# Gathers of embedding rows issued in pairs, with a wait for each preceding pair

## The diff under test

`fetch_a` waits, ahead of its third, fifth and seventh gather of a tile, until all earlier gathers of that tile have landed. `fetch_b` does so ahead of its third and last gather. A gather adds 16 to its slot's semaphore when it has landed; `rows_a(c - 2)` and `rows_b(c - 2)` are the counts that earlier chunks left in that semaphore.

```diff
@@ fetch_a
                 if c >= 2:
                     pool.wait_ge(a_summed, n - ROW_RING + 1)
                 for i in range(SUMMED[c], NA):
+                    if i > SUMMED[c] and (i - SUMMED[c]) % 2 == 0:
+                        pool.wait_ge(rows_a_in[n % ROW_RING], rows_a(c - 2) + 16 * (i - SUMMED[c]))
                     pool.indirect_dma_start(rows[:, n % ROW_RING, i, :], None, gathered[i],
                                             bass.IndirectOffsetOnAxis(ap=idc[:, n, i:i + 1], axis=0)
                                             ).then_inc(rows_a_in[n % ROW_RING], 16)
@@ fetch_b
                 if c >= 2:
                     pool.wait_ge(b_summed, n - ROW_RING + 1)
                 for i in range(NA, NL):
+                    if i == NL - 1:
+                        pool.wait_ge(rows_b_in[n % ROW_RING], rows_b(c - 2) + 16 * (NB - 1))
                     pool.indirect_dma_start(rows[:, n % ROW_RING, i, :], None, gathered[i],
                                             bass.IndirectOffsetOnAxis(ap=idc[:, n, i:i + 1], axis=0)
                                             ).then_inc(rows_b_in[n % ROW_RING], 16)
```

## What the kernel has to compute

```python
e = jnp.stack([tbl_0[ids[:, 0]], ..., tbl_38[ids[:, 38]]], axis=1)   # (2048, 39, 64)
s = jnp.sum(e, axis=-1)
z = s[:, _ROW] * s[:, _COL]            # 741 pairs, _ROW < _COL
h = jnp.concatenate([z, dense_ctx], axis=1)                          # (2048, 757)
h = jnp.maximum(h @ W_top1 + b_top1, 0.0)                            # 512
h = jnp.maximum(h @ W_top2 + b_top2, 0.0)                            # 256
y = h @ W_top3                                                       # (2048, 1)
```

## Where the time went without the edit

| what | us |
|---|---|
| time, median of 3 runs | 199.25 (195.01 to 207.3) |
| time of the profiled execution | 197.34 |
| its span in the profile | 195.5 |
| TensorE (PE) busy | 168.6 (86%) |
| VectorE (DVE) busy | 144.7 (74%) |
| GpSimd (POOL) busy | 121.0 (62%) |
| ScalarE (ACT) busy | 81.2 (42%) |

### Its profile

How to read it: one execution, slowest core, us unless ns; L and a number is a source line. 1 busy time by engine, 2 the same in 40 slices (tenths; PEclk the granted TensorE clock), 3 DMA queues, 4 the chain that set the end, 5 groups by cost and what they waited for, 6 DMA issues and landing times.

```text
span 195.5 us, 4360 instructions
## 1 busy us (share of the span) xinstructions
PE 168.6 (86%) x1646; PEld 110.7 (57%) x1659; DVE 144.7 (74%) x384; ACT 81.2 (42%) x144; POOL 121.0 (62%) x124
## 2 busy tenths in 40 slices
PE   0287879579997799989979969999989999999993
PEld 0244333124772267747767645587767657777882
DVE  1305648999797999999988949998889992936140
ACT  0075768998106851265213501543141053544223
POOL 6778787878777877777777878777777820000000
PEclk9999999957999579999999999999999999999999
DMA  6999999982899999987999995111698100000000
GB/s 213 410 325 307 367 403 383 412 338 50 286 402 390 389 329 355 387 331 210 342 392 307 211 365 184 27 24 28 173 235 310 31 17 2 2 3 0 0 0 0
DMA packets 13558, 43.70 MB, mean 223 GB/s; under 512 B 3217, under 2 KB 4257, under 8 KB 13409
## 3 DMA queue, kind: packets, MB, share of 16 engines
q1 hardware_dynamic: 9392, 39.42, 56.1%
q0 software_dynamic: 3712, 3.81, 8.1%
q10 hardware_dynamic: 432, 0.19, 0.4%
HBM read 43.14 MB, written 0.27 MB: 222 GB/s over the span
## 4 chain that ended last, share of the span: by engine, by line
PE 58%; DMA 24%; DVE 10%; ACT 3%; issue 2%; ACTq 0%; another core or an unknown queue 0%; SPq 0%; DVEq 0%
PE ph L1226 10%; DMA mid_hots<-shelf_scratch 9%; PE ph L1230 8%; PE ph L1227 8%; DMA stage<-early 7%; DMA stage<-middle 5%; PE g L1165 4%; PE ph L1246 4%; PE ph L1250 4%; PE ph L1247 4%; DMA bc<-bconst 3%; PE s L1205 3%; PE g L1119 3%; PE g L1140 3%; DVE picked L563 2%
## 5 line engine op out<-in xcount | busy, mean ns | idle before, releaser
L429 POOL DMA_INDIRECT rows<-tab,idc x68 | 70.0, 1029 | 21.6 <-issue 20.1
L438 POOL DMA_INDIRECT rows<-tab,idc x48 | 48.5, 1009 | 14.6 <-issue 14.6
L1226 PE MATMUL ph<-z_hi,w_hi 126*128 126x512 f32 (+1 forms) x96 | 41.8, 436 | 0.0
L1230 PE MATMUL ph<-z_lo,w_hi 126*128 126x512 f32 (+1 forms) x96 | 37.7, 393 | 0.0
L1227 PE MATMUL ph<-z_hi,w_lo 126*128 126x512 f32 (+1 forms) x96 | 37.6, 392 | 0.0
L536 DVE TENSOR_SCALAR hots<-hots,fc 125x2048 bf16<-125x2048 bf16 x28 | 20.8, 752 | 7.9 <-ACT hots L876 7.9
L563 DVE SCALAR_TENSOR_TENSOR picked<-slot_b,fc,g 128x512 bf16<-128x512 bf16 x28 | 20.3, 740 | 6.7 <-PE g L1140 4.9
L933 ACT ACTIVATE h_hi<-ph 128x512 fp32r<-128x512 f32 x16 | 9.6, 599 | 31.9 <-PE ph L1230 31.2
L1226 PEld LDWEIGHTS ph<-z_hi,w_hi 126*128 126x128 f32 (+1 forms) x96 | 18.1, 188 | 7.0 <-issue 3.8
L927 ACT CAST z_hi<-z 126x512 fp32r<-126x512 f32 (+1 forms) x24 | 14.8, 621 | 16.0 <-DVE z L616 15.8
L616 DVE TENSOR_TENSOR z<-factors,s 126x512 f32<-126x512 f32 (+1 forms) x24 | 15.8, 680 | 7.0 <-ACT factors L916 6.1
(11 more groups left out here) (88 smaller groups left out, 239.1 us busy)
## 6 DMA issues: line engine op xcount, KB each, us to landing
stage<-middle SPq DMA_DIRECT2D x17, 800.0 KB
hots<-shelf_scratch SPq DMA_DIRECT2D x17, 512.0 KB, 10.7
stage<-early SPq DMA_DIRECT2D x3, 768.0 KB
stage<-middle SPq DMA_DIRECT2D x3, 750.0 KB
stage<-early SPq DMA_DIRECT2D x3, 640.0 KB
rows<-tab,idc POOLq DMA_INDIRECT x116, 5.8
slot_b<-slot_scratch SPq DMA_DIRECT2D x8, 224.0 KB, 12.1
stage<-early SPq DMA_DIRECT2D x3, 512.0 KB
```

Source lines behind the costliest of these rows:

```text
L429: pool.indirect_dma_start(rows[:, n % ROW_RING, i, :], None, gathered[i], bass.IndirectOffsetOnAxis(ap=idc[:, n, i:i + 1], axis=0)).then_i ...
L438: pool.indirect_dma_start(rows[:, n % ROW_RING, i, :], None, gathered[i], bass.IndirectOffsetOnAxis(ap=idc[:, n, i:i + 1], axis=0)).then_i ...
L1226: pe.matmul(ph[m][:, :], hi, z_hi[0:n, zi, :], start=(k == 0), stop=False)
L1230: mm = pe.matmul(ph[m][:, :], hi, z_lo[0:n, zi, :], start=False, stop=(k == KCH - 1))
```

## Measured

Run time went up by 49.2%.

The changed kernel takes 291.71 us (median of 10 runs, 290.32 to 294.61), the kernel before 199.16 us in the runs beside it. The ratio is 1.492, with a 95% interval of 1.482 to 1.503: slower by half.

A forecast was written before the change was run, and what follows sets the result against it. The prediction took GpSimd to become the bottleneck: 40 waits at 2.25 us add 90 us, so the last gather starts at 247 us, lands at 250 and leaves 25 us, a 275 us span, about 277 us timed, range 240 to 325 us.

The forecast's parts named there:

- The mechanism: GpSimd's one chain of gathers: 40 stops until the gather just issued has landed add 90 us and make GpSimd the bottleneck.
- the count of 40: Waits on GpSimd: 24 among the middle fields' gathers plus one for each of 16 tiles of the large fields.
- the price of a wait: Each GpSimd wait costs landing time, estimated 3.5 us, less the 1.25 us that pass anyway: 2.25 us.
- The stretch from the start of the last gather to the end: End of the span: last gather starts at 247 us, lands at 250, leaves 25 us of work.
- The forecast that landing would get shorter: Gather landing, median 5.8 us before, estimated at 3.5 us with fewer gathers in flight and other transfers spread out.
- the second reason: Gather landing: two gathers in flight instead of about five, one of two grounds for the estimate of 3.5 us.
- The strongest way to the other side: GpSimd's pairs land within about 1.5 us, waits cost some 10 us, free 11 us cover them; 200 us, within 2%: 0.02.
- VectorE did wait at nearly every sum: VectorE, whose order is fixed, waits for GpSimd at nearly every sum of gathered rows; no size given.

## Afterwards

### Why the prediction was right

- Main cause: GpSimd became the bottleneck, because it issues all 116 gathers in one sequence and now stops 40 times in it until the gather issued just before has landed. That took the kernel from 199.16 to 291.71 us. The profile puts 125.9 us of idle time before those 40 gathers, 12.0 us of which (0.30 us each) stand before any gather. The 113.9 us that are left, less 3.9 us by which GpSimd's busy time was shorter, are 110.0 us; the last gather starts at 266.7 us in place of 156.8 us, 109.9 us later.
- That it is landing and not the stop as such that costs was shown by two runs. With all 40 waits kept but pointed at rows gathered a chunk earlier, the kernel took 199.43 us beside 198.25 us of the kernel before. With the 40 waits asking only for the first gather of the preceding pair, 1.25 us earlier in issue, the last gather came forward by 46 us and the time was 252.9 us. With the waits of the three large fields alone, 16 of the 40, it was 235.29 us.
- The forecast was 277 us within 240 to 325 us; 291.71 us was measured. The mechanism (GpSimd's one chain, lengthened by each wait), the count of 40 and the direction held. The step that was too small is the price of a wait: 2.25 us forecast (landing 3.5 us less the 1.25 us that pass anyway), 113.9/40 = 2.85 us measured. Of the 0.6 us, 0.26 us is a term that was left out, the time from landing to GpSimd's next start: landing of the second gather ends at 5.64 + 6.01 = 11.65 us, the third starts at 11.91 us. The rest is landing time, some 3.8 us on average (2.85 + 1.25 - 0.26) in place of 3.5. Over 40 waits that is 24 us, less the 3.9 us by which GpSimd was busy for a shorter time: the last gather started at 266.7 us, with 247 us forecast. The 3.5 us was a judgement between the 2.4 and the 5.8 us read in the kernel before, and a single price for all waits; in fact 21 waits left GpSimd idle for 1.7 to 2.0 us and 19 for 2.4 to 8.0 us. That one price came as near to their mean as it did is in part luck.
- The stretch from the start of the last gather to the end was forecast at 28 us (3 us to land, 25 us of the last chunk's work) and measured at 25.4 us. Before, 38.7 us lay there, since the rows were there some 11 us before VectorE came to sum them. So the span grows by 109.9 - 13.3 = 96.6 us, which is 292.1 - 195.5.
- The forecast that landing would get shorter held: the median over the whole span went from 5.8 to 2.8 us. Of the two reasons given for it, other transfers spread over a longer run and two gathers in flight in place of about five, only the first is borne out. With 20 of 43.7 MB of the other transfers left out, and all waits kept, the median between 65 and 110 us fell from 4.2 to 2.5 us, and the time to 267.61 us. Against the second reason speak the traces, though no run tests it alone: beside little other traffic gathers issued back to back in the kernel before land in 2.5 us in the median (122 to 141 us), as pairs do after, and beside heavy traffic pairs still need 5.7 us where back-to-back gathers needed 6.1 us (4 to 40 us). The Trainium skill, "DMA: Bandwidth & Descriptors", section "SWDGE vs HWDGE vs iDMA", says that each DMA engine takes turns between the queues that GpSimd's and the other issuers' transfers feed; the run with fewer other transfers is consistent with it, as a gather landed sooner when the other queues carried less (2.5 us in place of 4.2 us), but no run shows the turns themselves.
- The strongest way to the other side, a pair landing within 1.5 us of its last start so that the waits fit into the 11 us that were free at the end, did not come about: late in the run (240 to 264 us), with the DMA engines busy for 0.11 of the time, a gather still needs 2.4 us from its start. The Trainium skill, "DMA: Bandwidth & Descriptors", section "Anatomy of one DMA — SWDGE (gpsimd) path", gives a transfer issued by GpSimd a fixed cost of about 2.0 us, whatever its size; the shortest landing here, 2.4 us with the 0.94 us of the issuing instruction in it, is of that order; no run here varies the size.
- VectorE did wait at nearly every sum, as forecast: 26 of 32, for 107.6 us. Those waits follow from the late gathers. They are not an addition to them, as the chain of work runs through GpSimd and the landings up to 264 us.
- TensorE's granted clock fell from 0.965 to 0.813 on average, and its busy time rose by 24.3 us. This is no part of the 96 us by the chain: TensorE has 7% of it, at the end, and from 264 us on the granted clock is 1.00. The low clock stands in stretches where TensorE was idle much of the time (granted 0.61 of full speed, so mostly the lower of its two levels, from 30 to 60 us, 16.4 us busy of 30), and there GpSimd's landings set the pace. No run held the clock up; that the lower clock cost no time rests on the trace alone.

### What to carry to other kernels

A wait put between gathers on the engine that issues them costs the landing time less what has passed since the awaited issue, each time, and all of them add up in one sequence; count them, and compare the sum with the time that lies free behind the last gather. If transfers must be held back, let the wait aim at one issued long enough ago that it has surely landed: with that aim 40 waits made this kernel 0.8% slower. Do not expect a gather to land sooner because fewer of them are in flight: here the other traffic set the landing time. Take the landing time from stretches that carry as much other traffic as the waits will meet, and add the 0.26 us from the landing to the next start.

### What the runs showed of the hardware that was not expected

A gather of 128 rows by GpSimd takes at least 2.3 to 2.4 us from start to landing in every run, and up to 9.4 us in the changed kernel where other transfers ran beside it. Issued back to back or in pairs, gathers land in 2.5 us in the median beside little other traffic, and in 6.1 and 5.7 us beside heavy traffic. GpSimd's next gather starts about 0.26 us after the landing that it waited for. A wait on a semaphore that is met already is not to be seen in GpSimd's timeline: the gap between gathers stays 0.30 us.
